# VectorE's order in one stage of a decoder layer: the inverse of the softmax sums behind q's cosine product

### What does this kernel compute?

```python
q, k = q * cos + rotate_half(q) * sin, k * cos + rotate_half(k) * sin   # 16 heads of 128
scores = where(in_window_of_64, q @ k.T / sqrt(128), -inf)
x = layernorm(x + (softmax(scores) @ v) @ w_o.T)
energy = (ctx @ Wq.T + bq) @ (ctx @ Wk.T + bk).T
x = layernorm(x + x @ softmax(energy).T)
x = layernorm(x + x @ weight.T + 16 * lora(x, top 2 of 8 experts by gate))
```

### What was edited?

In VectorE's program, q's cosine product of stage p+2 now stands in front of the inversion of stage p's sums, and its two sine products stay behind it. In 13 listed stages the side work also stands in front of the inversion, ahead of the cosine product; in the other stages with side work (19, 23, 24, 27, 28) it stands behind the inversion as before. No instruction is added or taken away, and the other engines' programs are the same.

```diff
-            def rotate(u, ready, rotated, src, n):
-                dve.wait_ge(ready, u + 1)
-                wait(dve, rotated, u)
+            def by_cos(src, n):
+                dve.tensor_tensor(both(rope[:, n, :]), both(src[:, :]), table(cosT[:, :]), ALU.mult)
+
+            def by_sin(src, n):
                 h = HD // 2
...
                 dve.tensor_tensor(both(rope[0:h, n + 1, :]), both(src[h:HD, :]), table(sinT[h:HD, :]), ALU.mult)
                 return dve.tensor_tensor(both(rope[h:HD, n + 1, :]), both(src[0:h, :]), table(sinT[0:h, :]), ALU.mult)
 
+            def q_scale_cos(u):
+                dve.wait_ge(q_ready, u + 1)
+                wait(dve, q_rotated, u)
+                by_cos(bank_q, 0)
+
+            def q_scale_sin(u):
+                by_sin(bank_q, 0).then_inc(q_scaled, 1)
...
+            LIGHT = (4, 5, 6, 7, 8, 9, 10, 11, 18, 20, 21, 25, 30)
...
                 if p >= UNITS - 2:
                     head_low(p - 2)
+                if p in LIGHT:
+                    between(p)
+                if p + 2 < UNITS:
+                    q_scale_cos(p + 2)
                 invert_sums(p)
-                between(p)
+                if p not in LIGHT:
+                    between(p)
                 if p + 2 < UNITS:
-                    q_scale(p + 2)
-                if p + 2 < UNITS:
+                    q_scale_sin(p + 2)
                     k_scale(p + 2)
```

More of the change, by code:

```diff
@@ L661, in _, with both, table @@
         def _(dve):
-            def rotate(u, ready, rotated, src, n):
-                dve.wait_ge(ready, u + 1)
-                wait(dve, rotated, u)
-                h = HD // 2
[L667 to L673, removed]
+            def both(rows):
+                return rows.rearrange("p (b n) -> p b n", b=2)
+            def table(rows):
+                return rows.unsqueeze(1).to_broadcast([rows.shape[0], 2, SEQ])
+            def by_cos(src, n):
+                dve.tensor_tensor(both(rope[:, n, :]), both(src[:, :]), table(cosT[:, :]), ALU.mult)
+            def by_sin(src, n):
+                h = HD // 2
                 dve.tensor_tensor(both(rope[0:h, n + 1, :]), both(src[h:HD, :]), table(sinT[h:HD, :]), ALU.mult)
                 return dve.tensor_tensor(both(rope[h:HD, n + 1, :]), both(src[0:h, :]), table(sinT[0:h, :]), ALU.mult)
+            def q_scale_cos(u):
[4 more added lines that the diff above has]
+                by_sin(bank_q, 0).then_inc(q_scaled, 1)
             def q_scale(u):
-                rotate(u, q_ready, q_rotated, bank_q, 0).then_inc(q_scaled, 1)
+                q_scale_cos(u)
+                q_scale_sin(u)
             def k_scale(u):
-                rotate(u, k_ready, k_rotated, bank_k, 2).then_inc(k_scaled, 1)
+                dve.wait_ge(k_ready, u + 1)
+                wait(dve, k_rotated, u)
+                by_cos(bank_k, 2)
+                by_sin(bank_k, 2).then_inc(k_scaled, 1)
             def mask_and_max(u):
```

### Where does the old version spend its time?

How to read it: one execution, slowest core, us unless ns; L and a number is a source line. 1 busy time by engine, 2 the same in 40 slices (tenths; PEclk the granted TensorE clock), 3 DMA queues, 4 the chain that set the end, 5 groups by cost and what they waited for, 6 DMA issues and landing times.

```text
span 315.0 us, 6054 instructions
## 1 busy us (share of the span) xinstructions
PE 304.2 (97%) x1860; PEld 273.3 (87%) x1860; DVE 245.9 (78%) x847; ACT 214.5 (68%) x683; POOL 163.8 (52%) x164
## 2 busy tenths in 40 slices
PE   7989999999999999999999999999999999989992
PEld 6679888999998998898999998899899988989881
DVE  3798887878988888777778898878877897681673
ACT  3558777776778886776766656777665657677362
POOL 2646668686474656667674543434444550440223
PEclk9999999999999999999999999999999999999997
DMA  7552131242070212121010100011111100000001
GB/s 254 171 135 68 34 102 67 102 116 91 3 261 6 69 35 69 33 69 33 35 35 33 35 33 21 15 34 35 33 34 35 35 2 0 1 2 0 33 36 67
DMA packets 9807, 17.92 MB, mean 57 GB/s; under 512 B 1200, under 2 KB 2480, under 8 KB 9648
## 3 DMA queue, kind: packets, MB, share of 16 engines
q1 hardware_dynamic: 9632, 17.28, 17.4%
q10 hardware_dynamic: 144, 0.26, 0.2%
HBM read 16.49 MB, written 1.05 MB: 56 GB/s over the span
## 4 chain that ended last, share of the span: by engine, by line
PE 55%; DVE 5%; ACT 5%; issue 3%; POOL 2%; POOLq 0%; ACTq 0%; DVEq 0%
PE bank_y L302 9%; PE bank_q L302 7%; PE bank_v L302 7%; PE bank_k L302 7%; PE bank_o L414 4%; PE bank_s L384 4%; PE bank_o L416 3%; PE bank_s L382 3%; ACT probs L953 2%; PE bank_v L481 1%; PE bank_o L399 1%; PE bank_o L400 1%; PE bank_v L511 1%; DVE rope L673 1%; DVE rope L675 1%
## 5 line engine op out<-in xcount | busy, mean ns | idle before, releaser
L1171 POOL TENSOR_TENSOR qk_lo<-stage,qk_hi 128x512 fp32r<-128x512 f32 x32 | 41.3, 1289 | 114.0 <-ACT qk_hi L917 114.0
L953 ACT ACTIVATE probs<-masked,nmin 128x128 f32<-128x128 f32 x128 | 50.4, 395 | 62.5 <-issue 30.4
L686 DVE CUSTOM_DVE_ANT_0 masked<-bank_s,mask 64x128 f32<-64x128 f32 (+1 forms) x192 | 50.3, 287 | 1.4
L1187 POOL TENSOR_TENSOR qr<-rope 128x512 f32<-128x512 f32 x32 | 41.4, 1294 | 4.7 <-DVE rope L675 4.7
L1187 POOL TENSOR_TENSOR kr<-rope 128x512 f32<-128x512 f32 x32 | 41.4, 1295 | 3.2 <-DVE rope L675 3.2
L963 ACT ACTIVATE probs<-probs,rinv 128x128 f32<-128x128 f32 x128 | 40.8, 390 | 1.7 <-DVE rinv L707 1.2
L302 PE MATMUL bank_y<-o_hi,head_hi 128*128 128x256 f32 x128 | 36.7, 287 | 0.1
L302 PE MATMUL bank_y<-o_hi,head_lo 128*128 128x256 f32 x128 | 36.2, 283 | 0.0
L302 PE MATMUL bank_y<-o_lo,head_hi 128*128 128x256 f32 x128 | 36.1, 282 | 0.0
L302 PE MATMUL bank_v<-v_hi,x_hi 128*128 128x512 f32 (+1 forms) x80 | 31.9, 398 | 0.0
L384 PE MATMUL bank_s<-kr,qr 128*128 128x192 f32 x128 | 31.4, 327 | 0.0
(11 more groups left out here) (202 smaller groups left out, 864.5 us busy)
## 6 DMA issues: line engine op xcount, KB each, us to landing
stage<-w_qk_dram SPq DMA_DIRECT2D x31, 256.0 KB, 2.8
stage<-w_v_dram SPq DMA_DIRECT2D x8, 256.0 KB, 2.8
stage<-w_o_dram SPq DMA_DIRECT2D x8, 256.0 KB, 3.8
acc<-x_nat_dram SPq DMA_DIRECT2D x1, 1024.0 KB, 7.1
rope<-x_T_dram SPq DMA_DIRECT2D x2, 256.0 KB, 4.1
acc<-ctx_T_dram SPq DMA_DIRECT2D x1, 512.0 KB, 5.1
acc<-x_T_dram SPq DMA_DIRECT2D x1, 512.0 KB, 4.8
out_dram<-acc SPq DMA_DIRECT2D x2, 256.0 KB, 2.5
```

What stands on the lines that cost most here:

```text
L686: return dve.tensor_tensor_reduce(cols(masked[rows, b, o:o + S0]), scored, cols(mask[rows, o:o + S0]), -SCALE, 3e38, ALU.add, ALU.min, nmi ...
L953: last = act.activation(probs[:, u % 2, b, o], masked[:, b, o], ACT.Exp, bias=nmin[:, b, c:c + 1], scale=-1.0, accum_out=rsum[:, 2 * b + c ...
L1171: pool.tensor_tensor(qk_part(qk_lo, u), staged(u % 2), qk_part(qk_hi, u).bitcast(F32), ALU.subtract).then_inc(lo_done[u % 2], 1)
L1187: pool.tensor_tensor(dst[:, u % 2, :], rope[:, n, :], rope[:, n + 1, :], ALU.add).then_inc(rotated, 1)
```

### How fast was the old version?

| what | before |
|---|---|
| time, median of 3 runs | 316.96 us (316.91 to 317.05) |
| the profiled execution: its time, its span | 317.03 us, 315.0 us |
| TensorE busy | 304.2 us, 97% of the span, granted clock 0.995 |
| VectorE, ScalarE, GpSimd busy | 245.9 us (78%), 214.5 us (68%), 163.8 us (52%) |
| all waits that TensorE's matmuls show, seven groups | 4.1 us in total, none twice |
| one middle stage, from its first score product (150.37 us) to the next stage's (158.59 us) | 8.22 us |
| VectorE's idle time before the 32 inversions of sums | 28.1 us, on ScalarE's exponentials |
| VectorE's idle time before q's 32 cosine products | 10.9 us, 8.3 of it on q's projection |
| one cosine product, one sine product, one `head_low` | 0.69 us each (the second sine product 0.68) |

### What was predicted before the run?

The prediction took TensorE, 97% busy, to bound the kernel. It summed 316.96 us + 1.7 us (new waits behind the heavy stages) + 0.4 us (early odd stages) to 319.0 us, range 316.6 to 321.2.

### Faster or slower?

The edit hardly moved the run time (+0.42%).

The changed kernel takes 318.32 us (median of 6 runs, 318.27 to 318.39), the kernel before on the same chip 316.95 us: 1.37 us more, a ratio of 1.0042 with a 95% interval of 1.0031 to 1.0053.

What follows compares the result with a forecast made beforehand.

Steps and rivals of the forecast that it cites:

- TensorE bounds the kernel: All 32 stages: TensorE is 97% busy and hardly waits, so removing VectorE's 0.95 us idle per stage buys little.
- Heavy side work behind the cosine product: Stages after 19, 23 and 27: VectorE's late head part makes TensorE's transposes wait, together 1.7 us of new waits.
- The term for stage 28: Stage 28: head part ends at 260.7 instead of 259.1, so the transposes due at 260.0 wait about 0.7 us.
- The same 0.7 us in stage 24: Stages 23 to 24: the same wait of the transposes for the head part as in 27 to 28, about 0.7 us.
- the half of it after stage 19: After stage 19, with one norm and one sum: about half of the 0.7 us wait.
- 0.4 us in early odd stages: Early odd stages: ScalarE's scaling starts some 0.5 us later, mostly absorbed; perhaps 0.1 us lost in a few, 0.4 together.
- that growth, 0.15 us a stage: Plain stages: VectorE's stage grows by about 0.15 us, with the inversion behind q's cosine product.
- The rival: VectorE catches up sooner, short waits for it go (0.8 us scores' bank, 0.2 us head part): 316.0 us; faster: chance 0.12.

### Why the time came out inside the range, and what was wrong in the sum

The main cause of the 1.37 us: the inversion of the softmax sums, and in five of the 32 stages the heavy side work too (stages 19, 23, 24, 27 and 28: the ranks and weights of the gates, one norm and one sum), were put behind q's cosine product, which has to wait for TensorE. VectorE idles as much as before (28.1 us on the exponentials and 8.3 on q's projection became 0.8 and 30.9 us), but ScalarE's scaling, VectorE's later products and its head part (the low part of a finished head) now come after that wait, and where they have no slack, TensorE waits in turn.

Four kernels, each with one part of it, measured the parts: with the heavy side work alone behind the cosine product 0.46 us more, with the inversion alone late in stages 0 to 12 0.38 us, in stage 30 0.45 us, in stage 29 0.07 us. Each of these has an interval of some 0.3 us to either side, so that they add up to 1.36 us is partly luck. The lengths of the stages in the traces of these four kernels give 0.52, 0.35, 0.30 and 0.12 us. In the changed kernel the three stages behind the heavy ones took another 0.18 us, because the inversion stands on the same chain there. With the inversion late in all stages and the side work in front of everything the kernel took 0.73 us more. The late inversion is thus the larger share by the medians; the intervals overlap.

- **TensorE bounds the kernel, so removing VectorE's idle time buys nothing.** Right: a plain stage stayed as it was (8.22 us before, 8.23 after), with the inversion 1.58 us later in it and ScalarE's scaling 0.48 us later, about as estimated (1.65 and 0.5 us).
- **Heavy side work behind the cosine product delays the next stage's transposes.** Right in its mechanism: with the side work of every stage in front of the cosine product, the three stages behind the heavy ones went back to their lengths of before (9.95, 9.95 and 10.78 us), and with only stage 27's ranks behind it, stage 28 grew from 10.78 to 11.17 us. Its size was wrong: 1.7 us was predicted, 0.46 us measured alone and 0.70 us in the changed kernel's trace.
- **The term for stage 28, 0.7 us: the transposes wait that long for the head part.** It took 0.42 us. The transposes were due where the estimate had them (260.01 us before), but the head part ended 0.42 us sooner within the stage than estimated. From the start of the cosine product to the start of the first sine product the estimate had 2.95 us (0.7 for the cosine product, 0.15 for the inversion, 2.1 for the ranks), the trace has 2.42 us. The 2.1 us had been counted from the start of the inversion, so they held it a second time (0.09 us), and they held a wait of 0.3 us inside one of the ranks' instructions that the new order doesn't have; the ranks alone took 1.73 us. The other way, the estimate left out the 0.15 us that pass between the end of the head part and the transposes.
- **The same 0.7 us in stage 24.** It was 0.18 us: stage 23 takes 8.63 us and stage 27 8.41 us, so VectorE had 0.22 us more to come in. And the half of it after stage 19 was 0.08 us. Each term is what is left when slack is taken from a delay of about the same size (in stage 28 0.75 us from 1.17, in stage 24 0.97 from 1.15, in stage 20 0.24 from 0.31), so that an error of 0.2 us in either is most of the term.
- **0.4 us in early odd stages, because ScalarE's scaling comes late.** The size is that of the kernel with only stages 0 to 12 late, 0.38 us, but that is luck: neither the places nor all of the paths are right. The loss is in stages 2 and 7, and probably 12. In stages 7 and 12 it does come through ScalarE, whose copy out of a PSUM bank, right behind the scaling, holds up TensorE's next values in that bank (0.22 and 0.25 us later, part of it made up within the stage); what marks stage 7 is that in stage 6 q's cosine product waits 1.98 us for GpSimd's sum of the products before it, which holds the inversion up with it. In stage 2 it comes from VectorE's own products, pushed back by 0.1 us in stage 0. The estimate had that growth, 0.15 us a stage, and gave it no price.
- **What was left out: the end.** The estimate stopped at stage 28. In stage 30 the sums of the third norm, one of the 13 listed pieces of side work, stood in front of the inversion, and the kernel with this alone took 0.45 us more. There ScalarE has hardly any slack: it waited 0.24 us for the inverse sums before and 0.84 us after, and the last transposes, behind its copies and its next scaling, came 0.24 us later. In the trace what follows the scores of stage 31 is 0.30 us longer.
- **The rival, a gain of 1 us because the short waits for VectorE vanish.** Wrong: TensorE's waits for the head part went from 0.2 us in one place to 0.7 us in three, and its wait before the last scores from 0.8 to 0.9 us.

So the mechanism that carried the largest term was right, and the sum of 2.1 us was 0.7 us too high: against the kernels with one part each it had 1.24 us too much for the heavy stages (1.7 against 0.46) and nothing for the last two late inversions (0.45 and 0.07). That the time lies well inside the range owes something to these two errors, which partly cancel.

### What carries over to other kernels?

An idle slot on an engine that isn't the bottleneck is free, and moving work into it can still cost: put in front only what doesn't itself wait for the bottleneck. Here q's cosine product did, so the inversion behind it, which another engine was waiting for, and the side work behind it, which had filled just that wait, became late. Before such a move, write down for each instruction that comes later who waits for it and with how much slack, and do it for the last stages too, where the filling work runs out.

### What did the runs show of the hardware that was not expected?

A small VectorE product of two SBUF operands (128x2) took 0.45 us in the kernel before and 0.16 us in the changed one. Before, it ran beside a GpSimd sum of 128x512 and ended with it:

```profile
251.57 1.28 POOL L1187 TENSOR_TENSOR kr<-rope 128x512 f32<-128x512 f32 x1
...
252.42 0.45 DVE L800 TENSOR_TENSOR ebias<-nlmax,rstd 128x2 f32<-128x2 f32 x1
```

GpSimd's sum ended at 252.85 us, VectorE's product at 252.87; in stage 23 the two ended at 216.51 and 216.53. In the changed kernel GpSimd was idle at that time. The Trainium skill states such a lock in "SBUF — State Buffer", section "Summary: rules for kernel authors": a VectorE instruction with two SBUF inputs and a GpSimd instruction that reads SBUF don't run together, the later one waits for the first. The trace agrees in these two cases, with 0.3 us each; no run here varied it by itself.

From the end of the head part to the start of the transposes that waited for it passed 0.15 us, in three kernels alike (260.82 to 260.97, 260.36 to 260.51, 260.29 to 260.44), and from the end of ScalarE's copy of the values to TensorE's next product in that bank 0.14 us (74.06 to 74.20); the wait view gave 0.26 and 0.20 us for waits that cost the stage about 0.4 us by the starts of its matmuls.
